# A decoder layer on one core: the rounding to fp8 ends in the transposes, and FFN passes span two PSUM banks

### Which function is being tuned?

```python
def _fp8(x):
    return x.astype(jnp.float8_e4m3fn).astype(jnp.float32)

def _reorder_quantize_x(x, idx):
    scale = jnp.max(jnp.abs(x)) / GLOBAL_DIV
    xr = (x / scale)[:, idx]
    scale_x = jnp.max(jnp.abs(xr), axis=1, keepdims=True) / FP8_MAX
    qx = _fp8(xr / scale_x)
    return (qx, scale_x, scale)
...
    xf = x.reshape(B * S, H)
    qx, sx, sc = _reorder_quantize_x(xf, up_reorder_index)
    g = _qlinear(qx, sx, sc, w_gate, up_reorder_index, out_idx=down_reorder_index)
    u = _qlinear(qx, sx, sc, w_up, up_reorder_index, out_idx=down_reorder_index)
    t = jax.nn.silu(g) * u
    qt, st, sct = _reorder_quantize_x(t, down_reorder_index)
    y = _qlinear(qt, st, sct, w_down, down_reorder_index)
```

### What was edited?

The subtraction goes to TensorE. VectorE takes `max(big, least)` in place in bf16, then one pass multiplies the value by its inverse scale and adds that magnitude, in fp32 (`t_sum`, `z_sum`); ScalarE's copies `t_val` and GpSimd's products `z_val` are gone. For each 128x128 block TensorE adds two matmuls in one PSUM region: the bf16 magnitude against the identity, and the fp32 sum against minus the identity. The transposes therefore fill fp32 PSUM, two banks for one tile of t. Gate's and up's chunks lie in neighbouring banks, and the scaling of gate, the Silu, GpSimd's product and the product with up each run once over 704 columns. Gate runs two tiles ahead, the rounding of tile `n` stands in tile `n`'s own turn, and TensorE's filler matmuls at the end are left out.

```diff
-    WARM_UP_START, WARM_UP_FFN, WARM_UP_LAST = 8, 6, 3
+    WARM_UP_START = 8
...
+        GATE_BANK, UP_BANK, DOWN_BANK, LAST_DOWN_BANK = 0, 2, 5, 4
+        gate_both, up_both = psum[:, 0:2, 0:FF // 2], psum[:, 2:4, 0:FF // 2]
+        qt_both = psum[:, 6:8, :].rearrange("p b c -> p (b c)")
+        QT_PARTS = ((0, 4), (4, FT))
...
             def scale_silu(n):
-                for k in range(2):
-                    cols = slice(k * FH, (k + 1) * FH)
-                    gp.wait_ge(silu_done, 2 * n + k + 1)
-                    gp.tensor_tensor(sg[:, n % 2, cols], sg[:, n % 2, cols], wsb_gu[:, 1, cols],
-                                     ALU.mult).then_inc(sg_scaled, 1)
+                gp.wait_ge(silu_done, n + 1)
+                if n >= 2:
+                    gp.wait_ge(t_sum_ready, n - 1)
+                gp.tensor_tensor(sg[:, n % 2, :], sg[:, n % 2, :], wsb_gu[:, 1, :], ALU.mult).then_inc(sg_scaled, 1)
...
+            def rounded_T(h, part):
+                lo, hi, b, at = Z_PARTS[h][part]
+                pe.wait_ge(z_sum_ready, hi)
+                for j in range(lo, hi):
                     for c in range(KC):
-                        last = pe.transpose(bb[:, k * P:(k + 1) * P],
-                                            qx[:, h * SEQ + j, c * P:(c + 1) * P], identb[:, :])
+                        out_T = bank[b][:, at + ((j - lo) * KC + c) * P:at + ((j - lo) * KC + c + 1) * P]
+                        pe.matmul(out_T, z_big[:, j, c * P:(c + 1) * P], identb[:, :], start=True, stop=False)
+                        last = pe.matmul(out_T, z_sum[:, j, c * P:(c + 1) * P], minus_ident[:, :], start=False, stop=True)
                 last.then_inc(qxT_ps, 1)
...
             def activations_T(n):
...
-                        last = pe.transpose(bb[:, t * P:(t + 1) * P], qt[:, n % 2, t * P:(t + 1) * P], identb[:, :])
+                        out_T = qt_both[:, t * P:(t + 1) * P]
+                        pe.matmul(out_T, t_big[:, n % 2, t * P:(t + 1) * P], identb[:, :],
+                                  start=True, stop=False)
+                        last = pe.matmul(out_T, t_sum[:, n % 2, t * P:(t + 1) * P], minus_ident[:, :],
+                                         start=False, stop=True)
                     last.then_inc(qtT_ps, 1)
...
             for n in range(1, NT + 1):
-                if n + 2 < NT and n + 2 != SEQ:
-                    gate(n + 2)
+                activations_T(n - 1)
+                if n + 1 == SEQ:
+                    gate(SEQ + 1)
                 if n + 1 < NT:
                     up(n + 1)
                 if n + 2 == SEQ:
-                    pe.wait_ge(x2_ready, 4)
-                    rounded_T(1, 0, QX_BANKS[1][0])
-                    rounded_T(1, 1, QX_BANKS[1][1])
-                    gate(n + 2)
-                if n == NT - 1:
-                    pe.wait_ge(g1_ready[0], NT)
-                    keep_busy(WARM_UP_LAST, 0)
-                activations_T(n - 1)
-                if n == NT - 1:
-                    keep_busy(WARM_UP_LAST, 0)
+                    rounded_T(1, 0)
+                    gate(SEQ)
+                if n + 1 == SEQ:
+                    pe.wait_ge(qxT_out, 4)
+                    rounded_T(1, 1)
                 down(n - 1)
+                if 3 <= n and n + 3 < NT:
+                    gate(n + 3)
...
-            def t_over_scale(n):
+            def t_magnitude(n):
                 act.wait_ge(t_inv_ready, n + 1)
                 if n >= 2:
-                    act.wait_ge(qt_ready, n - 1)
-                magnitude(t_big[:, n % 2, :], t_sb[:, n % 2, :], t_inv[:, n, 1:2]).then_inc(t_big_ready, 1)
-                for k in range(2):
-                    cols = slice(k * FH, (k + 1) * FH)
-                    copy(t_val[:, n % 2, cols], t_sb[:, n % 2, cols], scale=t_inv[:, n, 0:1]).then_inc(t_val_ready, 1)
+                    act.wait_ge(qtT_ps, n - 1)
+                magnitude(t_big[:, n % 2, 0:FF], t_sb[:, n % 2, :], t_inv[:, n, 1:2]).then_inc(t_big_ready, 1)
...
+            for n in range(3, NT):
+                t_T(n - 1)
+                if n + 1 == SEQ:
+                    z_T(1, 1)
+                t_magnitude(n)
+                if n + 2 < NT:
+                    silu(n + 2)
+                output_scale(n)
+            t_T(NT - 1)
...
+                def z_magnitude(n):
+                    dve.wait_ge(z_big_ready, n + 1)
+                    v.tensor_scalar(z_big[:, n, :], z_big[:, n, :], M_LEAST, None, ALU.max).then_inc(z_mag_ready, 1)
+                def z_rounding(n):
+                    dve.wait_ge(z_mag_ready, n + 1)
+                    v.scalar_tensor_tensor(z_sum[:, n, :], dev_sb[:, n, :], z_inv[:, n:n + 1], z_big[:, n, :],
+                                           ALU.mult, ALU.add).then_inc(z_sum_ready, 1)
...
-            def sum_t(n, k):
-                cols = slice(k * FH, (k + 1) * FH)
+            def least_magnitude(n):
                 dve.wait_ge(t_big_ready, n + 1)
-                dve.wait_ge(t_val_ready, 2 * n + k + 1)
-                v.scalar_tensor_tensor(t_val[:, n % 2, cols], t_big[:, n % 2, cols], M_LEAST,
-                                       t_val[:, n % 2, cols], ALU.max, ALU.add).then_inc(t_sum, 1)
-
-            def difference_t(n):
+                v.tensor_scalar(t_big[:, n % 2, 0:FF], t_big[:, n % 2, 0:FF], M_LEAST, None, ALU.max
+                                ).then_inc(t_mag_ready, 1)
+
+            def t_rounding(n):
+                dve.wait_ge(t_mag_ready, n + 1)
...
-                for lo, hi in ((0, FF),) if n < NT - 1 else ((0, FPAD // 2), (FPAD // 2, FF)):
-                    v.scalar_tensor_tensor(qt[:, b, lo:hi], t_big[:, b, lo:hi], M_LEAST, t_val[:, b, lo:hi],
-                                           ALU.max, ALU.subtract).then_inc(qt_ready, 1)
+                for lo, hi in ((0, FF),) if n < NT - 1 else ((0, QT_PARTS[0][1] * P), (QT_PARTS[0][1] * P, FF)):
+                    v.scalar_tensor_tensor(t_sum[:, n % 2, lo:hi], t_sb[:, n % 2, lo:hi], t_inv[:, n, 0:1],
+                                           t_big[:, n % 2, lo:hi], ALU.mult, ALU.add).then_inc(t_sum_ready, 1)
...
             scale_gate(0)
+            scale_gate(1)
             for n in range(NT):
-                if n + 1 < NT:
-                    scale_gate(n + 1)
                 activations(n)
...
                 t_maximum(n)
+                t_scales(n)
...
+                t_inverse(n)
...
+                elif n + 2 < NT:
+                    scale_gate(n + 2)
                 if n >= 2:
                     scale_down(n - 2, bank[DOWN_BANK])
+                least_magnitude(n)
+                t_rounding(n)
```

More of the change, by code:

```diff
@@ L77, in decoder_layer_kernel @@
         pv = area[:, PAIRS * HID:].rearrange("p (h k i) -> p h k i", h=HALVES, k=PAIRS)
-        g1, sg, t_val = (area[:, i * 2 * FF:(i + 1) * 2 * FF].rearrange("p (b j) -> p b j", b=2)
-                                for i in range(3))
+        g1, sg = (area[:, i * 2 * FF:(i + 1) * 2 * FF].rearrange("p (b j) -> p b j", b=2) for i in range(2))
         QS = SEQ - 1
@@ L127, in decoder_layer_kernel @@
         z_inv_big = sb("z_inv_big", [P, NT])
-        z_val = x_sb
+        z_sum = x_sb
         z_big = sb("z_big", [P, NT, HID], BF16)
-        qx = sb("qx", [P, NT, HID], BF16)
         qxT = sb("qxT", [P, NT, KC, P], BF16)
         t_sb = sb("t_sb", [P, 2, FF])
-        t_big = sb("t_big", [P, 2, FF], BF16)
+        t_big = sb("t_big", [P, 2, FPAD], BF16)
+        t_sum = sb("t_sum", [P, 2, FPAD])
         t_max = sb("t_max", [P, NT])
@@ L144, in decoder_layer_kernel @@
         identb = sb("identb", [P, P], BF16)
+        minus_ident = sb("minus_ident", [P, P])
         ones = sb("ones", [P, P])
         warm = sb("warm", [P, 1])
-        bank = [es.enter_context(nc.psum_tensor(f"bank{i}", [P, 512], F32)) for i in range(8)]
-        FFN_BANKS = [(0, 1), (2, 3)]
-        QT_BANK, DOWN_BANK = 6, 7
+        psum = es.enter_context(nc.psum_tensor("psum", [P, 8, 512], F32))
+        bank = [psum[:, i, :] for i in range(8)]
+        GATE_BANK, UP_BANK, DOWN_BANK, LAST_DOWN_BANK = 0, 2, 5, 4
+        gate_both, up_both = psum[:, 0:2, 0:FF // 2], psum[:, 2:4, 0:FF // 2]
+        qt_both = psum[:, 6:8, :].rearrange("p b c -> p (b c)")
+        QT_PARTS = ((0, 4), (4, FT))
         X1_BANKS = [(6, 7), (4, 5)]
         XM_BANKS = [(0, 1), (6, 7)]
-        QX_BANKS = [(6, 7), (4, 5)]
+        Z_PARTS = [((0, 1, 6, 0), (1, 3, 7, 0), (3, 4, 6, HID)), ((4, 6, 4, 0), (6, 8, 4, 0))]
         QKV_BANKS = [(0, 1, 2, 3), (2, 3, 4, 5)]
@@ L198, in decoder_layer_kernel @@
                              "w_scale_ready", "w_round", "x2_ready", "z_inv_ready", "z_scale_ready",
-                             "qx_ready", "t_ready", "t_inv_ready", "t_sum", "t_max_ready", "t_scale_ready",
-                             "qt_ready", "o1_ready", "y_last_ready"))
-        g1_ready = [sem("g1_chunk0_ready"), sem("g1_chunk1_ready")]
```

(185 more changed lines are left out.)

59 lines of the change are left out of this document (13 added, 46 removed).

### What did one profiled run look like?

The page is one execution under the profiler, slowest core; times in us unless marked ns, Lnnn a source line. Parts: engine busy times, 40 slices in busy tenths (PEclk is TensorE's granted clock), DMA queues, the critical chain, the costliest instruction groups (busy, mean ns, idle before and its releaser), DMA issues.

```text
span 132.7 us, 1805 instructions
## 1 busy us (share of the span) xinstructions
PE 99.6 (75%) x553; PEld 73.4 (55%) x553; DVE 113.3 (85%) x222; ACT 80.4 (61%) x170; POOL 69.4 (52%) x98
## 2 busy tenths in 40 slices
PE   4749999799999899799976937263858845363980
PEld 4638574589788788699844813140433523232960
DVE  0559799898899999958568899999999999999962
ACT  4057696727679874696545452992677483936740
POOL 8878987876299800136307601758047628092200
PEclk9999999999999999999999995555555589655589
DMA  4999103233000000000000000000000110102012
GB/s 80 277 371 241 40 0 96 69 99 99 0 5 0 0 5 0 0 0 0 5 0 0 0 0 0 0 0 2 0 0 0 44 40 0 40 0 80 2 40 79
DMA packets 6089, 5.68 MB, mean 43 GB/s; under 512 B 1504, under 2 KB 5472, under 8 KB 6080
## 3 DMA queue, kind: packets, MB, share of 16 engines
q1 hardware_dynamic: 4800, 4.13, 10.4%
q0 software_dynamic: 544, 1.44, 3.8%
q10 hardware_dynamic: 736, 0.00, 0.3%
HBM read 4.53 MB, written 1.05 MB: 42 GB/s over the span
## 4 chain that ended last, share of the span: by engine, by line
PE 39%; DVE 21%; issue 13%; POOL 11%; ACT 10%; DMA 3%; SPq 0%; DVEq 0%; ACTq 0%; POOLq 0%
PE bank L406 7%; PE bank L430 5%; POOL wgu_sb L296 5%; ACT w_big L715 4%; PE bank L543 4%; PE bank L393 3%; DMA x_sb<-in_x_dram 3%; DVE t_sb L1140 3%; DVE area L1128 3%; PE bank L443 3%; PE bank L496 3%; PE bank L419 3%; PE bank L610 3%; DVE t_scale L1152 2%; DVE stats L964 2%
## 5 line engine op out<-in xcount | busy, mean ns | idle before, releaser
L346 POOL TENSOR_TENSOR area<-area,wsb_gu 128x352 f32<-128x352 f32 x16 | 17.1, 1092 | 16.0 <-ACT area L820 16.0
L496 PE MATMUL bank<-qguT,qxT 128*128 128x352 bf16 x64 | 16.8, 416 | 5.2 <-DVE x_sb L1096 3.2
L286 POOL TENSOR_TENSOR rstd<-veps,neg_half 128x4 f32<-128x4 f32 x4 | 4.9, 1237 | 22.9 <-DVE veps L980 22.8
L543 PE MATMUL bank<-qwdT,qtT 128*128 128x256 bf16 x48 | 10.1, 370 | 8.5 <-ACT qtT L712 8.5
L496 PEld LDWEIGHTS bank<-qguT,qxT 128*128 128x128 bf16 x64 | 7.7, 125 | 11.4 <-DVE x_sb L1096 3.6
L964 DVE BATCH_NORM_STATS2 stats<-x_sb 128x6 f32<-128x256 f32 x24 | 8.6, 413 | 6.1 <-DMA x_sb<-in_x_dram 4.7
L715 ACT ACTIVATE t_big<-t_sb,t_inv 128x704 bf16<-128x704 f32 x8 | 7.0, 879 | 10.5 <-DVE t_inv L1157 10.5
L543 PEld LDWEIGHTS bank<-qwdT,qtT 128*128 128x128 bf16 x48 | 5.4, 126 | 11.9 <-ACT qtT L712 10.3
L532 PE MATMUL bank<-identb,qt 128*128 128x128 bf16 x48 | 5.9, 286 | 6.7 <-DVE qt L1172 6.6
L393 PE MATMUL bank<-wqkvT,z1T 128*128 128x384 f32 (+1 forms) x32 | 10.5, 485 | 0.0
L532 PEld LDWEIGHTS bank<-identb,qt 128*128 128x128 bf16 x48 | 4.3, 127 | 10.2 <-issue 8.1
(11 more groups left out here) (133 smaller groups left out, 270.4 us busy)
## 6 DMA issues: line engine op xcount, KB each, us to landing
out_dram<-x_sb SPq DMA_DIRECT2D x8, 128.0 KB, 1.7
wd_sb<-in_L_ffn_w_down_dram SPq DMA_DIRECT2D x2, 352.0 KB, 5.9
x_sb<-in_x_dram SPq DMA_DIRECT2D x2, 256.0 KB, 3.8
x_sb<-in_x_dram SPq DMA_DIRECT2D x1, 512.0 KB, 7.2
ctx_sb<-in_ctx_dram SPq DMA_DIRECT2D x1, 512.0 KB
wqkv_sb<-n_L_attn_weight_qkv_dram SPq DMA_DIRECT2D x1, 384.0 KB, 5.3
wproj_sb<-_L_attn_weight_proj_dram SPq DMA_DIRECT2D x1, 256.0 KB
wgu_sb<-in_L_ffn_w_gate_dram,idx_sb POOLq DMA_INDIRECT x6
```

The lines of the kernel that those rows point to most:

```text
L346: gp.tensor_tensor(sg[:, n % 2, cols], sg[:, n % 2, cols], wsb_gu[:, 1, cols], ALU.mult).then_inc(sg_scaled, 1)
L496: last = pe.matmul(bank[FFN_BANKS[k][a]][:, 0:FH], qxT[:, n, c, :], qguT[:, c, a, k * FH:(k + 1) * FH], start=(c == 0), stop=(c == KC - 1))
L543: last = pe.matmul(bank[b][:, 0:HID], qtT[:, n % 2, t, :], qwdT[:, t, :], start=(t == 0), stop=(t == FT - 1))
```

### How long did it take before?

| | |
|---|---|
| median of 3 runs (133.73 to 134.82) | 133.81 us |
| profiled execution, its own time | 134.52 us |
| profiled execution, span | 132.7 us |
| busy, share of the span: VectorE, ScalarE, TensorE, GpSimd | 85%, 61%, 75%, 52% |
| 84 to 133 us, L532: 48 bf16 transposes of t, busy in all | 5.9 us |
| 84 to 133 us, L496: 36 gate and up matmuls, busy in all | 10.5 us |
| 84 to 133 us, L543: 48 down matmuls, busy in all | 10.1 us |
| 84 to 133 us, L712: copy of six transposes out of PSUM, mean | 0.80 us |
| 84 to 133 us, L1172: difference over 704 columns, mean (0.89 at its shortest) | 1.16 us |
| the last reciprocal of t (L1157), merged row's end | 122.71 us |
| last instruction of VectorE, end | 130.6 us |

### What happened to the run time?

The kernel now needs 6.2% more time.

The changed kernel is slower: 143.40 us (median of 10 runs, 141.46 to 147.99) against 134.47 us for the kernel before on the same chip (median of 10, 133.73 to 136.54). The ratio is 1.0618, with a 95% interval of 1.0561 to 1.0675; it compares the fast executions alone, six of the changed kernel (141.46 to 143.47 us) and eight of the kernel before (133.73 to 134.82 us).

A forecast was written before the change was run, and what follows sets the result against it. VectorE was taken to pace the tiles from about 78 us on. Five tiles (2.2 us), the end (2.2 less 0.9) and z's second half (0.8) sum to -4.3 us: 129.5 us, 8 in 10 between 125.5 and 134.5.

The forecast's parts named there:

- the loop of a tile: Steady tiles: rounding, transposes, copy out, magnitude, maximum, next rounding; taken as 5.6 us a tile, five tiles saving about 2.2 us.
- a gain of 0.8 us: Rounding the second half of z, without the wait for GpSimd's product, was to save about 0.8 us.
- The size of one fp32 matmul: In a tile's transposes, six fp32 matmuls take about 2.6 us (430 ns each), half that at the higher clock.
- VectorE's side: Per tile: two half sums removed, a 0.3 us maximum added, joined passes saving 0.05 us each, about 5.2 us needed.
- The end: From last reciprocal to end of last difference, 4.6 us shrink by some 2.2, fp32 transposes taking back 0.9.
- The clock: TensorE's granted clock, 0.57 in its densest window and 0.86 in the next, should rise with the extra matmuls.
- The way to the other side: TensorE stays at 1.2 GHz, some 7 us a tile, ending at about 136.5 us; 0.15 for slower by over 1%.

### Why was the prediction wrong?

The forecast was 129.5 us, 125.5 to 134.5; the time is 143.40 us, 1.0618 of the kernel before (1.0561 to 1.0675).

The main cause is the fp32 matmuls that the change gives to TensorE. With a bf16 operand in their place, and order and passes of the change as they are (the rounding to fp8 left out), the kernel took 133.12 us, some 10 us less than the changed kernel and 0.9889 of the one before. In the kernel before, the same fp32 matmuls added to each transpose, with nothing else changed, made 139.68 us of 134.33. Each is two instructions in the trace and takes 0.28 us at 2.4 GHz and 0.53 to 0.54 at 1.2, next to 0.06 and 0.11 for a bf16 transpose.

**The step that failed** is the price of that work outside the steady tiles. The prediction charged the fp32 matmuls to the loop of a tile and to the last tile, and put z down as a gain of 0.8 us, with nothing for z's own fp32 matmuls. But z's blocks are transposed just ahead of the gates that need them, with nothing beside them to hide behind. In the first half the changed kernel spends 2.7 us on eight blocks (70.23 to 72.90) where 0.6 was spent before (66.95 to 67.56). In the second half z, t and z again, at a granted clock of 0.50 for most of it, hold the chain of waits that ends last for 12.3 us; with bf16 operands 7.2. With z's pairs alone in bf16 the kernel took 137.96 us, a ratio of 1.0261 where the changed kernel has 1.0618: some 4.8 us, the term that was left out. With t's pairs alone in bf16 it took 136.10 us (1.0147); in that trace 3.5 of the 6.0 us won lie between the second and the fifth maximum, so t's work too was dear there, and not only in the steady tiles. The trace before had the sign: the transposes of the second half's z stood on its chain of waits, 0.83 us for six. The lines are the first half's z, and the second half's on the chain, in the kernel before (start us, us), and then the first half's on the chain of the changed kernel:

```profile
66.95 0.61 PE L488 MATMUL bank<-identb,qx 128*128 128x128 bf16 x8
93.34 0.83 PE bank L488 x6
```

```profile
70.23 0.06 PE psum L487
70.28 0.28 PE psum L488 x2
...
72.61 0.29 PE psum L488 x2
```

**The size of one fp32 matmul** was too low as well. The forecast took 430 ns, the mean of a row of filler matmuls. That row counts two instructions for each matmul, and their spans overlap, so its mean is not the price of one. It came near by luck: on the chain of the trace before, three fillers in a row took 1.28 us, 0.43 each, at a granted clock of 0.50 (start us, us; six instructions).

```profile
123.73 1.28 PE bank L551 x6
```

In turn with the bf16 parts, as the change has them, one takes 0.53 to 0.54. Six are 3.2 us at the lower clock and 1.7 at the higher; the forecast said 2.6 and 1.3.

**The loop of a tile** was seen rightly: from 120 us on the chain of the changed kernel goes round by transposes, magnitude, maximum and rounding. Forecast were 5.1 us at 2.4 GHz and 6.5 at 1.2. The maxima of tiles 4 to 7 stand 5.35, 5.34 and 6.68 us apart; in the 6.68 the granted clock fell to 1.2 GHz in the transposes. But only these three steps run at that pace, and the step ahead of them, from tile 3, took 9.24 us where the kernel before had 6.25. The three took 6.28, 6.05 and 5.42 before, so they give 0.4 us together, where 2.2 for five were forecast.

**VectorE's side** was right: the added maximum takes 0.34 us (estimate 0.3), the joined passes 0.88 to 0.89 for 0.94, and VectorE's busy time fell by 8.6 us. It bought nothing, for VectorE no longer set the pace: it was busy 5.47 us of the 8 from 100 to 108 us, with TensorE at 7.22.

**The end** was forecast to save 1.3 us and saves 0.7, from the eighth maximum to VectorE's last instruction. From the last reciprocal to the last rounding it shrank from 4.6 to 3.3 us, not to 2.4.

**The clock** was forecast to rise with the fuller TensorE. It was 0.96 and 1.00 in the two windows from 108 us, and with the fp32 matmuls added in the kernel before it was 1.00 in both, where the kernel before had 0.86 and 0.50. But it came after the stretch that cost most: from 100 to 108 us, with TensorE busy for 7.22 of 8 us, it was 0.50.

**The way to the other side** was named: TensorE at 1.2 GHz setting the pace, 136.5 us. That is what happened, not in the steady tiles but in the change from one half to the other. Its time was too short, for it left out z.

The new order has a price that the runs do not isolate. With all pairs in bf16 the first maximum still comes 1.2 us later after the projections than before, and with z's pairs alone in bf16 it is the same 1.2. It may be that a second half of a joined pass can no longer start while the first is on the next engine; this was not tested. From the first to the second maximum the changed kernel takes 0.6 us more than before, and the kernel with all pairs in bf16 takes 1.8 more; 1.2 of the 1.8 are one VectorE instruction, the scaling of two numbers a row, which took 1.47 us there and 0.23 in the changed kernel. Whether ScalarE's queue adds to the loss stays open: with one magnitude ahead of a copy of z the kernel took 141.11 us, with an interval of 1.0329 to 1.0678 that holds 1.0618.

### What carries over to other kernels?

Work moved from the busiest engine to another is priced stretch by stretch at the receiver, not by its mean load. Look first at the places where its present work of that kind already stands on the chain of waits: there the added time counts in full, and an fp32 matmul takes nearly twice as long when the clock is low (0.28 and 0.53 us). An fp32 matmul in a transpose's place is not a transpose: in these traces the pair of a bf16 and an fp32 matmul costs about six times a bf16 transpose (0.34 and 0.06 us). So keep the operand in bf16 where the numbers allow it, or keep the subtraction on the other engine for tiles that nothing hides.

### What did the runs show of the hardware that was not expected?

TensorE's granted clock fell in a stretch that the change does not touch, and only in some executions. The changed kernel's windows from 46 to 54 us, and those of the changed kernel with one instruction of ScalarE moved, which has the same work there:

```profile
46.00:50.00 4.00, 4.00 (x22) 3.55 (x23) 3.96 (x5) 2.44 (x5) 0.04 (x1) 0.66 0.01 4
50.00:54.00 4.00, 4.00 (x12) 3.25 (x12) 2.34 (x2) 1.98 (x3) 0.00 (x0) 0.50 0.00 0
```

```profile
46.00:50.00 4.00, 4.00 (x29) 3.54 (x29) 3.95 (x5) 3.17 (x7) 0.23 (x1) 1.00 0.01 4
50.00:54.00 4.00, 3.53 (x18) 2.72 (x17) 3.96 (x6) 1.66 (x3) 0.00 (x0) 1.00 0.00 0
```

TensorE was busy 10.00 of 10 us from 30 to 40 us and 3.52 of 4 from 42 to 46 in the changed kernel, so no long idle stretch of that engine stands ahead of the fall; the other kernel had 4.00 of 4 and 3.52 of 4 in the same windows and did not fall. It costs 3.1 us (last projection's end at 70.23 against 67.12). The kernel before with the added fp32 matmuls shows it too (0.65 and 0.50), and the kernel with all pairs in bf16 in part (0.88 and 0.69), so it does not belong to the change's order or passes alone. The one trace of the kernel before itself does not show it, and its cause stays open.

VectorE's 7.9 of 8 us before were not all work. Its scaling of two numbers a row took 0.89 us at 105.10, 111.13 and 117.42 in the kernel before and 0.21 to 0.23 in all tiles but the first of the kernel with the added fp32 matmuls, at the same shape. In the changed kernel it took 0.77 to 0.99 in four tiles and 0.23 in the other four. The long ones end within 0.05 us of the end of a GpSimd instruction (in the kernel before 112.02 and 111.99 us, in the changed kernel 107.86 and 107.83). The traces thus read as if an instruction that is held up counts as busy; that GpSimd holds it was not tested by a run.
